# Attention and mixture of experts on one core: the second values' projection two slots later in TensorE's list

**Trace summary.** One profiled execution on the slowest core, in us unless ns is written; L12 is line 12 of the kernel. 1 busy time (PEld: TensorE's weight loads), 2 busy tenths in 40 slices (PEclk: granted clock), 3 DMA queues, 4 the chain that ended last, 5 costly groups with the idle time before them and its releaser, 6 DMA issues. The chain is left out here.

```text
span 1476.1 us, 38306 instructions
## 1 busy us (share of the span) xinstructions
PE 1419.9 (96%) x12957; PEld 1050.7 (71%) x12957; DVE 1208.0 (82%) x3510; ACT 871.5 (59%) x1907; POOL 723.9 (49%) x1133
## 2 busy tenths in 40 slices
PE   7789999999999999999999999999999888999996
PEld 4567777777777777777777777777777555777774
DVE  6668888888888888888888888888888873788887
ACT  3346677777776777777777776677776542222221
POOL 4113455545554455455445554555454441566666
PEclk9989999999999999999999999999999999999998
DMA  7987766766766767667776777777666303545541
GB/s 140 149 235 223 136 120 115 111 112 113 114 115 116 119 116 118 116 115 117 115 115 114 116 116 115 113 114 115 114 108 111 104 25 114 166 138 191 160 147 56
DMA packets 256675, 183.32 MB, mean 124 GB/s; under 512 B 35782, under 2 KB 255113, under 8 KB 256480
## 3 DMA queue, kind: packets, MB, share of 16 engines
q1 hardware_dynamic: 236240, 165.14, 60.5%
q10 hardware_dynamic: 13328, 12.00, 2.9%
q0 software_dynamic: 6912, 3.73, 0.9%
HBM read 55.78 MB, written 38.04 MB: 64 GB/s over the span
## 5 line engine op out<-in xcount | busy, mean ns | idle before, releaser
L1031 DVE TENSOR_REDUCE mx<-bank 128x2 f32<-128x512 f32 (+1 forms) x768 | 510.5, 673 | 137.2 <-PE bank L1513 104.4
L768 ACT ACTIVATE pt<-bank 128x512 f32<-128x512 f32 x768 | 438.4, 597 | 148.7 <-PE bank L1440 127.0
L1476 PE MATMUL bank<-xnT,weff 128*128 128x256 f32 x1024 | 249.6, 387 | 1.3 <-ACT xnT L860 0.8
L554 POOL TENSOR_TENSOR parts<-rest,parts 128x512 bf16<-128x512 f32 x128 | 149.0, 1164 | 195.7 <-ACT parts L785 195.7
L1476 PEld LDWEIGHTS bank<-xnT,weff 128*128 128x128 f32 x1024 | 188.5, 192 | 27.0 <-ACT xnT L860 1.0
L1516 PE MATMUL bank<-stack 96*128 96x256 bf16 x1024 | 198.1, 275 | 7.6 <-DVE mx L1031 7.1
L1438 PE MATMUL bank<-stack 128*128 128x256 bf16 x1024 | 196.9, 273 | 4.9 <-DMA stack<-mT 3.4
L1516 PEld LDWEIGHTS bank<-stack 96*128 96x128 bf16 x1024 | 86.2, 98 | 92.8 <-issue 42.8
L779 ACT ACTIVATE parts<-bank,bqk 128x256 bf16<-128x256 f32 x256 | 107.0, 469 | 65.6 <-PE bank L1476 61.1
L1664 PE MATMUL bank<-eT,ew 128*128 128x320 f32 x512 | 143.2, 433 | 0.8 <-ACT eT L902 0.8
L1440 PE MATMUL bank<-tri,identb 128*128 128x226 bf16 x512 | 133.8, 261 | 0.0
(11 more groups left out here) (170 smaller groups left out, 2677.0 us busy)
## 6 DMA issues: line engine op xcount, KB each, us to landing
stack<-parts SPq DMA_DIRECT2D x384, 128.0 KB, 5.8
stack<-parts SPq DMA_DIRECT2D x768, 64.0 KB, 2.6
slots_scratch<-zeros ACTq DMA_DIRECT2D x16, 650.0 KB, 7.0
xr<-x SPq DMA_DIRECT2D x32, 256.0 KB, 2.9
out<-obuf SPq DMA_DIRECT2D x32, 256.0 KB, 2.3
ew<-w_gate SPq DMA_DIRECT2D x32, 256.0 KB, 3.7
ew<-w_up SPq DMA_DIRECT2D x32, 256.0 KB, 4.8
ew<-w_down SPq DMA_DIRECT2D x32, 256.0 KB, 4.2
```

The lines of the kernel that those rows point to most:

```text
L554: pool.tensor_tensor(parts[:, j, 2, :], rest[:, j % 2, :], parts[:, j, 1, :], ALU.subtract).then_inc(lo_ready, 1)
L768: act.activation(pt[:, u % PTR, :], S2[u % 2][:, :], ACT.Exp).then_inc(p_ready, 1)
L1031: dve.reduce_max(dst, src, AX.X).then_inc(s1_read, 1)
L1476: last = pe.matmul(bank[:, t * WIN:(t + 1) * WIN], weff[:, b, c, qk * D + t * P:qk * D + (t + 1) * P], xnT[:, par, c, :], start=(c == 0), ...
```

**Old kernel.**

| what | value |
|---|---|
| median of 3 runs | 1475.87 us (1475.21 to 1476.41) |
| the profiled execution's own time | 1478.02 us |
| its span | 1476.1 us |
| granted TensorE clock, mean | 0.991 of full speed |
| TensorE busy | 1419.9 us, 96% of the span |
| VectorE busy | 1208.0 us, 82% |
| ScalarE busy | 871.5 us, 59% |
| GpSimd busy | 723.9 us, 49% |

**Computes.**

```python
x = x + layernorm(attn(layernorm(x)))
x = x + layernorm(moe(layernorm(x)))

# attn: two branches on the same input, each with an own projection ahead of it
local  = mha(x @ proj_local,  ..., windows of 128, masked)   # 16 heads of 16
glob   = mha(x @ proj_global, ..., windows of 256, masked)
fused  = w[0] * local + w[1] * glob
attn   = layernorm(fused) * gamma + beta

# moe: top-1 of 32 experts, capacity 1.25 * T / 32, silu(g) * u and a down projection
```

**Change tried.** Two numbers in the tables of slots: TensorE issues the projection `v1` (values of the second half of window b's rows) at slot 22 instead of 20, and ScalarE copies its result from PSUM into `v_pad` at slot 23 instead of 20. The order in which the projections take the two banks stays as it is.

```diff
-        PE_AT = {... "p3": 15, "v0": 17, "v1": 20, "g3": 1, "g0": 5, "g1": 12, "g2": 18}
-        ACT_AT = {... "mid3": 17, "v0": 17, "z": 22, "v1": 20, "norm0": 18}
+        PE_AT = {... "p3": 15, "v0": 17, "v1": 22, "g3": 1, "g0": 5, "g1": 12, "g2": 18}
+        ACT_AT = {... "mid3": 17, "v0": 17, "z": 22, "v1": 23, "norm0": 18}
```

More of the change, by code:

```diff
@@ L286, in attention_moe_program @@
         TR_USES = [("mT_g", 2, mT_ready[1], 1, 0), ("op", 3, f_ready, 1, 0), ("mT_l", 1, mT_ready[0], 1, 0)]
-        PE_AT = {"xnT": 0, "p0": 2, "x2T": 3, "mT_g": 4, "p1": 5, "lg": 5, "op0": 7, "op1": 9, "p2": 11, "cs": 14, "mT_l": 13, "p3": 15, "v0": 17, "v1": 20, "g3": 1, "g0": 5, "g1": 12, "g2": 18}
-        ACT_AT = {"xnT": 0, "xn2": 1, "p0": 2, "mT_g": 4, "x2T": 4, "mid0": 5, "p1": 5, "o_norm": 5, "mid1": 9, "gate": 10, "p2": 11, "f1": 14, "mid2": 14, "mT_l": 14, "p3": 15, "mid3": 17, "v0": 17, "z": 22, "v1": 20, "norm0": 18}
+        PE_AT = {"xnT": 0, "p0": 2, "x2T": 3, "mT_g": 4, "p1": 5, "lg": 5, "op0": 7, "op1": 9, "p2": 11, "cs": 14, "mT_l": 13, "p3": 15, "v0": 17, "v1": 22, "g3": 1, "g0": 5, "g1": 12, "g2": 18}
+        ACT_AT = {"xnT": 0, "xn2": 1, "p0": 2, "mT_g": 4, "x2T": 4, "mid0": 5, "p1": 5, "o_norm": 5, "mid1": 9, "gate": 10, "p2": 11, "f1": 14, "mid2": 14, "mT_l": 14, "p3": 15, "mid3": 17, "v0": 17, "z": 22, "v1": 23, "norm0": 18}
         DVE_AT = {"split_g": 0, "p0": 3, "fold_g1": 4, "p1": 7, "top": 7, "f": 9, "split_l": 8, "p2": 12, "route": 14, "fold_l0": 10, "p3": 16, "fold_l1": 15, "stats_x": 16, "stats_y": 17, "fold_g0": 22, "stats_x1": 23, "moments_x1": 0, "u3": 1, "u0": 6, "u1": 13, "u2": 18}
```

**Predicted.** The prediction took TensorE to bound the 32-window loop. Idle time less covered waits made 1.0 us more a step, over about 29 steps 29 us more, for a forecast of 1504.5 us, range 1491 to 1510.

**After the run.** Slower: a run takes 1.7% more time than it did.

The changed kernel takes 1501.94 us (median of 4 runs, 1500.72 to 1504.72) against 1476.14 us: a ratio of 1.0172 (95% interval 1.016 to 1.0184), or 25.8 us more. The profiled span is 1502.0 us at a granted clock of 0.992 (0.991 before), so the clock has no part in it. TensorE's busy time hardly moved (1418.7 us after, 1419.9 us before): what came in is idle time.

A forecast was written before the change was run, and what follows sets the result against it.

The forecast's parts named there:

- TensorE waiting at slot 21: TensorE's scores of slot 21 need the exponential of slot 19, so they can't start before about 640.45, against 640.68 before.
- the waiting normalisation: On ScalarE behind slot 18's exponential, the next input's normalisation waits 2.19 us for GpSimd, ahead of slots 19 and 20's exponentials.
- The 1.5 us of idle time: At slot 20 without the projection, TensorE has 0.54 us of work from 638.41, then idles about 1.5 us.
- about 0.5 us of short waits: Between scores of slot 21 and next slot 1, the projection covers about half of 1.04 us, making 4.43 us.
- The later evacuation: ScalarE's later copy of the projection's result has time until slot 2 of the next step and costs nothing.
- 29 steps of 1.0 us: About 29 steps have both the scores and the normalisation; each takes 1.0 us more, 29 us in all.
- The way to the other side: Normalisation released some 1.3 us earlier closes ScalarE's hole; covered waits gain 0.3 us a step: 1466 us; chance of faster 0.07.

**Why the prediction was right.**

The main cause of the 25.8 us: at slot 20 the projection's 1.73 us hid that ScalarE's exponentials come late, as they stand behind a normalisation that waits 2.20 us for GpSimd; VectorE's row maxima, late by less, were hidden with them. Moved to slot 22, the projection leaves TensorE idle for 1.52 us a step between the scores of slot 20 and those of slot 21. There it covers other short waits, which gives 0.52 us back, so a step grows from 35.61 to 36.60 us.

- *The change would leave TensorE waiting at slot 21 for the exponential of slot 19, which ScalarE holds behind the input's normalisation.* Right. That wait appears once in every step, 14 times in 500 us. With the normalisation put behind the exponentials of slots 19 and 20 it vanished, and the changed kernel went from 1.0172 to 1.0042 of the time before; the same move in the kernel before gave 0.9993 (0.9984 to 1.0003), no effect within the noise. So ScalarE's wait costs time only when nothing on TensorE covers it, and it is about three quarters of the loss (1.0172 - 1.0042 = 0.0130 of 0.0172).

- *The exponentials of slots 19 and 20 come only behind the waiting normalisation.* Right, and the trace after the change has the numbers: TensorE's last matmul for the scores of slot 19 starts at 651.90, that of slot 20 at 652.43, both over 1 us before 653.66, when ScalarE takes the first of them. ScalarE stood idle from 650.46 to 652.66, for 2.20 us, waiting with the normalisation, and then ran that first: it kept the order of its list. The Trainium skill says so in "PSUM — Partial Sum Buffer", section "Engine vs sequencer instructions": "ScalarE/VectorE/GpSimdE queues are strict FIFO." This trace agrees.

- *The 1.5 us of idle time were all put down to ScalarE.* The size was right, 1.52 us measured, but the account was short of one part. The first 0.64 us are VectorE's: the row scores of slot 20 wait for the row maximum of slot 18. As ScalarE's wait ends later, the two overlap and the sum doesn't change; but with the normalisation moved behind the exponentials in the changed kernel, VectorE still held TensorE 0.78 us a step, and the kernel took 1482.71 us, against 1476.8 for the kernel before, measured beside it. VectorE's part was read from the waits in the trace; no run took VectorE's work away.

- *The projection at slot 22 would cover about 0.5 us of short waits.* Right. From the scores of slot 21 to those of the next slot 1 it took 3.20 us before and 658.69 - 654.28 = 4.41 us after, where 4.43 had been forecast: 3.20 + 1.73 - 4.41 = 0.52 us were covered, and the wait of 0.16 us ahead of slot 1 is gone. The 0.5 was half of 1.04 us, split by guess between transposes and waits, and the guess lay close: in the trace before, the transposes took 0.44 us (642.89 to 643.33), so the waits were 0.60 us, of which 0.08 stayed.

- *The later evacuation, ScalarE's copy of the projection's result, would cost nothing.* Right: with the evacuation alone moved the kernel took 0.9996 of the time before (0.9987 to 1.0006), and with the evacuation at slot 22 instead of 23 the moved projection cost the same, 1.0178.

- *29 steps of 1.0 us: 29 us.* Mis-sized a little, by 3 us. Of the 29 steps 27 cost 0.99 us each; the first two, in which the pipeline still fills, cost 1.0 us together. So 27.7 us had been lost up to ScalarE's last copy of a transposed input (at 1107.10 us before, 1134.84 after). The last two steps with a values' projection gave 1.7 us of it back: there no input is left to normalise, so the wait for the exponential does not appear, while the projection still covers the waits behind it. The forecast counted those steps as nothing.

- *The way to the other side: the normalisation is released some 1.3 us earlier in the new rhythm, and the change makes the kernel faster.* It did not happen: its wait for GpSimd was 2.20 us, against 2.19 before.

**What to carry to other kernels.**

Before work is moved in an engine's list, look at what the other engines are doing under it: a piece that the bounding engine has to do anyway is free cover for a partner's wait, and moving it opens that wait, even though no work was added and no dependency touches it. Find the first instruction behind the gap whose start is fixed by the other engine (here the end of one exponential), and take the sum from there, not from the length of the piece that moves. A wait that is worth nothing when it is removed (0.9993 here) can be worth over 1% in another order (1.0172 against 1.0042). Two late partners can overlap, as ScalarE and VectorE do here: taking the longer wait away left 0.78 us of the other.
